# A graph network kernel: bias of layer 3 added by TensorE, factors read where they lie, signs of the sort made once

## The chip, the cores and the metric

The kernel runs on one core of one Trainium2 chip. The metric is the device time of one execution in microseconds, the median of several runs. The engines named below are TensorE (PE, its weight loads PEld), VectorE (DVE), ScalarE (ACT), GpSimd (POOL), which issues the indirect DMAs, and SyncE (SP), which issues the direct ones.

## The reference

Four graph layers on 100000 nodes of 64 features and 50000 edges, each followed by a residual sum and a layer norm:

```python
x = layernorm(x + hyperbolic_attention(x, W, c, edges))
x = layernorm(x + two_convolutions(x, src, dst, W1_1, W2_1, W1_2, W2_2))
x = layernorm(x + attention_of_4_heads(x, edges, W, att_src, att_dst, bias))
x = layernorm(x + edge_attention(x, edges, edge_attr, W, a))
```

Of these, two things matter here. A convolution of layer 2 is

```python
msg = (x[src] @ W1 + x[src] * x[dst] @ W2) / sqrt(deg_out[src] * deg_in[dst])
out = x @ W1 + segment_sum(msg, dst)
```

and layer 3 adds its `bias`, one row of 64, to every node. The kernel adds it early: with the two score columns that follow from it, the bias is a row of 66 that is added to the rows `b2`, which carry what layer 3 needs of each node and of each edge's end.

## The kernel before, in words

`gnn_kernel` calls one function per stage, and every stage ends with a barrier of all engines. `set_up` makes the weights. `order_edges` sorts the edges by source and by destination on chip and at the same time makes the first sums of all nodes. `attend_edges0` is layer 1, `convolve_edges1` (names e1) and `convolve_edges2` (names e2) are layer 2, `attend_edges` runs twice, and `finish_nodes` and `finish_edges` end layer 4. In the rows, tile names have lost their numbers, so that e1 and e2 both read as `e_`; the line tells them apart.

**The sort** (lines 381 to 1070) is a bitonic network of 16 levels and 136 steps, run twice, one order after the other; 65536 words lie as 128 rows by 512 columns. A step compares keys (`order_keys`, lines 652 to 654: a swap mask, the minima, the maxima) and then exchanges two loads by the mask (`order_loads`, lines 665 and 667: two predicated copies). The second copy needs the old low half, and ScalarE copies it ahead into `spare` (line 1001). At the start of each of the 16 levels `flip` turns the keys' signs by one bit of a Gray code: line 631 takes the bit, line 634 makes it +1 or -1, line 638 multiplies. Bits of the row number (level 10 and above) can't be compared across partitions, so there TensorE transposes keys and loads into PSUM (`turn`, lines 916 and 923) and ScalarE copies them back (`land`, lines 989, 992 and 993): key, and for each load its low half into `spare` and the whole. There are 14 such turns in a sort. Between the steps the same engines make the sums of 98 chunks of nodes, a pass of TensorE and ScalarE for each (lines 931 to 960, 1007 to 1029), in a fixed place of the program.

**e1** (lines 2412 to 2921) has 49 chunks and runs them as a software pipeline of rounds: in one round each engine works on several chunks of different age (`c0` to `c6`), in a written order. GpSimd issues 16 gathers a chunk (lines 2533 and 2536), four chunks ahead at most. VectorE's round ends with `node_heads` for the second half of a chunk (lines 2695 to 2697), which takes products of TensorE (line 2880) out of PSUM, and `node_bias` (line 2703), which adds the bias row to 16 rows of `b2` at once. TensorE makes each half of a round's products in the order y (line 2872), heads (2880), h (2888). The bias and other factors that are multiplied across a row are kept in a PSUM tile `factors`.

**e2** (lines 2923 to 3372) has the same form with 49 chunks and 8 gathers a chunk (line 3032). A round of VectorE: `norm` (3124 to 3128), `node_norm` (3168 to 3172), `running_sums` (the flags copied by line 3076, then eight sums, 3088), `x2_rows` (a copy of roots into PSUM, 3134, then 3139), `node_x3` (again a copy, 3177, then 3180), `both_parts` (3100 to 3106), `node_scores`, `y_rows` (3113), and `closing` (3151 to 3155 and the bias, 3157). TensorE's round: two turns (3315, 3306), `slot_products` (3329), `head_products` (3337), whose result `closing` waits for. ScalarE copies the turned tiles for TensorE (3221), but in its order behind the root of `node_norm` (3231).

What sets the order is the code itself: each engine's program is a list, and semaphores hold one engine for another.

```python
heads = products of x2_t with w2_pair          # TensorE, 4 a chunk half
v.tensor_tensor(rows, rows, bias...)           # VectorE, after the heads are out of PSUM
sp.wait_ge(b2_done.sem, b2_done.after(n))      # then SP stores b2
```

## Time and profile before

| | us |
|---|---|
| median of 3 runs | 7980.62 (7980.48 to 7987.24) |
| the profiled execution | 7990.91 |
| its span, first to last instruction | 7989.2 |
| busy in the span: DVE, POOL | 5563.0 (70%), 5200.0 (65%) |
| busy in the span: PE, ACT | 2985.7 (37%), 2917.5 (37%) |

The sort lies between some 72 and 1356 us of the span, e1 between 2967 and 4002, e2 between 4005 and some 4655. The shares of the whole span say little, since every stage has its own limit; each is read from its own rows.

### The profile page before, as it was taken

Reading aid. Unit: us, or ns where it says so; the run is one execution under the profiler, and the core shown is the slowest. Engines: PE = TensorE matmul, PEld = TensorE weight load, DVE = VectorE, ACT = ScalarE, POOL = GpSimd, SP = SyncE. Lnnn points to the kernel's source line nnn. Section 1 sums busy time; section 2 is a strip of 40 time slices with the busy share of each in tenths; the row PEclk is TensorE's granted clock in tenths of the full one; section 3 lists DMA queues with packets and bytes.
Section 4 is the critical chain, followed back from the end, with each engine's and each line's share of the span. In section 5 each row is a group of like instructions: output and inputs, shape, how many; then the busy total and the mean of one; then the engine's idle time right before and its main releaser. Section 6 shows DMA issues by size and latency. Waiting matters only on the chain. (4 is left out here: it accounts for less than half of the span.)

```text
span 7989.2 us, 77514 instructions
## 1 busy us (share of the span) xinstructions
PE 2985.7 (37%) x14049; PEld 2378.1 (30%) x14049; DVE 5563.0 (70%) x16528; ACT 2917.5 (37%) x6586; POOL 5200.0 (65%) x5145
## 2 busy tenths in 40 slices
PE   4776700211111116777756634454400000362322
PEld 1222200211111116666646634444300000252221
DVE  6667687877767757777879969999634444463764
ACT  3555523433333334444434436666500000121211
POOL 0003774777777767777666547777567777777677
PEclk9888855555555557888856655555555555675555
DMA  8884217111111115555579944444321111663321
GB/s 103 112 115 98 69 18 64 27 26 25 25 25 25 25 35 154 169 176 178 167 254 308 311 139 146 147 154 147 125 56 45 45 45 44 141 225 108 97 92 61
DMA packets 786583, 864.06 MB, mean 108 GB/s; under 512 B 469875, under 2 KB 483427, under 8 KB 779804
## 3 DMA queue, kind: packets, MB, share of 16 engines
q1 hardware_dynamic: 572556, 684.47, 30.1%
q0 software_dynamic: 163408, 175.42, 10.5%
q10 hardware_dynamic: 50240, 0.60, 0.6%
q14 instruction: 323, 2.65, 0.1%
q8 instruction: 56, 0.92, 0.0%
HBM read 419.15 MB, written 480.23 MB: 113 GB/s over the span
## 5 line engine op out<-in xcount | busy, mean ns | idle before, releaser
L164 POOL DMA_INDIRECT T<-slot_at,home_row x393 | 433.5, 1103 | 814.9 <-DVE home_row L728 676.1
L1244 POOL DMA_INDIRECT e_other<-X,index x392 | 426.4, 1088 | 179.2 <-issue 117.8
L1232 POOL DMA_INDIRECT e_ahead<-XA,index x392 | 417.4, 1065 | 178.8 <-issue 118.9
L3032 POOL DMA_INDIRECT e_got<-G,index x392 | 370.2, 944 | 244.1 <-issue 112.3
L1892 POOL DMA_INDIRECT e_mine<-T,index x392 | 394.6, 1007 | 203.0 <-issue 114.3
L3661 POOL DMA_INDIRECT out_rows<-e4s_out,index x392 | 419.0, 1069 | 165.3 <-issue 118.8
L2383 PE MATMUL e_turned<-ident,e_own_x 128*128 128x128 f32 x196 | 54.6, 434 | 1233.9 <-DVE e_own_x L1971 1233.9
L1904 POOL DMA_INDIRECT X<-e_row,index x392 | 421.4, 1075 | 125.3 <-issue 118.8
L3470 POOL DMA_INDIRECT rows<-X,index x392 | 398.1, 1015 | 129.9 <-issue 129.9
L1255 POOL DMA_INDIRECT XA<-e4d_sent,index x392 | 393.2, 1003 | 119.4 <-issue 118.8
L1244 POOL DMA_INDIRECT e4d_other<-X,index x392 | 375.0, 957 | 136.1 <-issue 118.2
L1895 POOL DMA_INDIRECT e_other<-T,index x392 | 384.8, 982 | 119.5 <-issue 119.5
L2533 POOL DMA_INDIRECT e_mine<-X,index x392 | 374.2, 955 | 130.6 <-issue 118.0
L2536 POOL DMA_INDIRECT e_got<-X,index x392 | 373.8, 954 | 119.5 <-issue 119.5
L2383 PEld LDWEIGHTS e_turned<-ident,e_own_x 128*128 128x128 f32 x196 | 35.0, 217 | 1244.5 <-DVE e_own_x L1971 974.8
L665 DVE COPY_PREDICATED sort_load<-sort_swap,sort_load 128x512 f32<-128x512 int32 x272 | 229.6, 844 | 247.4 <-ACT sort_spare L1001 210.2
L1703 ACT ACTIVATE e_z<-e_mine,e_share 128x64 f32<-128x64 f32 x1572 | 380.6, 333 | 36.3 <-DVE e_share L1563 36.1
L1776 PE MATMUL e_back<-w_heads,e_z_t 128*128 128x66 f32 x1600 | 321.9, 394 | 121.0 <-ACT e_z_t L1712 121.0
L1783 PE MATMUL e4d_spread<-e4d_diag,ones 128*128 128x128 f32 x2 | 0.8, 500 | 977.8 <-DVE e4d_diag L1603 977.8
L1776 PEld LDWEIGHTS e_back<-w_heads,e_z_t 128*128 128x128 f32 x1600 | 313.1, 304 | 138.5 <-ACT e_z_t L1712 107.2
L1765 PE MATMUL e_z_turned<-ident,e_z 128*128 128x128 f32 x800 | 181.0, 420 | 462.8 <-DVE e_z L1586 462.8
L1521 DVE SCALAR_TENSOR_TENSOR e_state<-e_state,e_ex,e_pay 128x64 f32<-128x64 f32 x1568 | 320.7, 278 | 0.0
(695 smaller groups left out, 13110.3 us busy)
## 6 DMA issues: line engine op xcount, KB each, us to landing
XA<-e_n_xa SPq DMA_DIRECT2D x49, 1056.0 KB, 5.2
SUMS<-e_state SPq DMA_DIRECT2D x49, 1056.0 KB
e4n_n_xa<-XA SPq DMA_DIRECT2D x49, 1056.0 KB, 5.3
X<-e_n_row SPq DMA_DIRECT2D x49, 576.0 KB
X<-pl_x SPq DMA_DIRECT2D x98, 268.0 KB, 2.2
e_n_x<-X SPq DMA_DIRECT2D x49, 536.0 KB
B<-e_n_b SPq DMA_DIRECT2D x49, 528.0 KB
e_n_b<-B SPq DMA_DIRECT2D x49, 528.0 KB, 6.7
```

Source lines behind the costliest of these rows:

```text
L164: gp.indirect_dma_start(out=words, out_offset=bass.IndirectOffsetOnAxis(ap=home_row[:, t:t + 1], axis=0), in_=slot_at[:, t:t + 1], in_offs ...
L1232: gp.indirect_dma_start(out=ahead[:, b, j, :], out_offset=None, in_=g.XA[0:SLOTS, :], in_offset=bass.IndirectOffsetOnAxis(ap=index_of(g, 0 ...
L1244: gp.indirect_dma_start(out=other[:, h, j, :], out_offset=None, in_=others[:, :], in_offset=bass.IndirectOffsetOnAxis(ap=index_of(g, s, 1, ...
L1255: gp.indirect_dma_start(out=target[:, :], out_offset=bass.IndirectOffsetOnAxis(ap=index_of(g, s, 2, n, j), axis=0), in_=sent[:, h, j, :], ...
L1703: last = a.activation(z[:, 1, j, q * D:(q + 1) * D], mine[:, h, j, 8:], ACT.Copy, scale=share[:, 1, j, q:q + 1])
L1776: last = t.matmul(back[:, j // 4, (j % 4) * (D + 2):(j % 4 + 1) * (D + 2)], lhsT=z_t[:, 2 * j + q, :], rhs=g.w_heads[:, q, :], start=(q == ...
L1892: gp.indirect_dma_start(out=mine[:, h, j, :], out_offset=None, in_=g.T0[:, :], in_offset=bass.IndirectOffsetOnAxis(ap=index_of(g, s, 0, n, ...
L1895: gp.indirect_dma_start(out=other[:, h, j, :], out_offset=None, in_=g.T0[:, :], in_offset=bass.IndirectOffsetOnAxis(ap=index_of(g, s, 1, n ...
L1904: gp.indirect_dma_start(out=g.X1[:, :], out_offset=bass.IndirectOffsetOnAxis(ap=index_of(g, s, 2, n, j), axis=0), in_=row[:, h, j, :], in_ ...
L2533: gp.indirect_dma_start(out=mine[:, h, j, :], out_offset=None, in_=g.X1[:, :], in_offset=bass.IndirectOffsetOnAxis(ap=index_of(g, s, 0, n, ...
L3470: gp.indirect_dma_start(out=g.rows[:, n * J + j, :], out_offset=None, in_=g.X3[:, :], in_offset=bass.IndirectOffsetOnAxis(ap=index_of(g, s ...
L3661: gp.indirect_dma_start(out=out_rows[:, :], out_offset=bass.IndirectOffsetOnAxis(ap=index_of(g, s, 2, n, j), axis=0), in_=out[:, h, j, :], ...
```

## The change

Three parts.

*The bias of layer 3.* `set_up` lays the bias row twice into `bias_pair`, a tile of one partition. In e1 and e2 TensorE follows each product of heads by a second one into the same PSUM columns, with a row of ones as weights and `bias_pair` as the moving operand. `node_bias`, line 3157 and the copies of the bias into PSUM are gone, and SP and TensorE wait for the step before.

*e2 without copies of flags and roots.* The running sums take their flag from `g.same`, and the two products of roots read `small` and `n_small` in SBUF. Lines 3076, 3134 and 3177 are gone.

*The sort.* The signs of all levels are made before the loop: 9 whole tiles for the column bits, in bf16, and one column for each of the 7 row bits, so that from level 10 on the flip is a multiplication by a scalar of each partition. At a turn ScalarE copies the high half of the keys and the whole loads; the low half of the keys and the kept half of the loads are read from PSUM by VectorE. Three tiles now share memory with others.

```diff
+                def level_signs():
+                    for i in range(IN_COLS):
+                        signed.done(v.tensor_scalar(bit[:, :], (gray if i else number)[:, :], max(i, 1), 1,
+                                                    ALU.arith_shift_right, ALU.bitwise_and), "bit")
+                        signed.done(v.tensor_scalar(signs[:, i, :], bit[:, :], -2.0, 1.0, ALU.mult, ALU.add), "sign")
+                    for i in range(IN_COLS, LEVELS):
+                        last = v.tensor_scalar(row_bits[:, i - IN_COLS:i - IN_COLS + 1], gray[:, 0:1], i, 1, ALU.arith_shift_right, ALU.bitwise_and)
+                    signed.done(v.tensor_scalar(row_signs[:, :], row_bits[:, :], -2.0, 1.0, ALU.mult, ALU.add), "sign")
...
                 step(v.tensor_tensor(gray[:, :], number[:, :], bit[:, :], ALU.bitwise_xor))
+                level_signs()
                 v.wait_ge(loaded, 16 * 7)
...
-                    signs.done(v.tensor_scalar(bit[:, :], (gray if i else number)[:, :], max(i, 1), 1,
-                                               ALU.arith_shift_right, ALU.bitwise_and), "bit")
-                    signs.done(v.tensor_scalar(sign[:, :], bit[:, :], -2.0, 1.0, ALU.mult, ALU.add), "sign")
-                    flipped.done(v.tensor_tensor(key[s][:, (n - 1) % 2, :], key[s][:, (n - 1) % 2, :], sign[:, :], ALU.mult))
+                    if i < IN_COLS:
+                        flipped.done(v.tensor_tensor(words, words, signs[:, i, :], ALU.mult))
+                    else:
+                        flipped.done(v.tensor_scalar(words, words, row_signs[:, i - IN_COLS:i - IN_COLS + 1], None, ALU.mult))
...
+                    if n in turns:
+                        low = net.halves(turned[:, 0:1, :], n)[0]
...
                     if n in turns:
                         v.wait_ge(landed.sem, landed.after(turns[n], "contrib"))
-                    v.wait_ge(copied.sem, copied.after(n))
+                        kept = net.halves(turned[:, 1:3, :], n)[0]
...
-                    landed.done(a.activation(key[s][:, (n - 1) % 2, :], turned[:, 0, :], ACT.Copy), "key")
+                    landed.done(a.activation(net.halves(key[s][:, (n - 1) % 2:(n - 1) % 2 + 1, :], n)[1], net.halves(turned[:, 0:1, :], n)[1], ACT.Copy), "key")
                     for w, name in enumerate(("other", "contrib")):
-                        copy = a.activation(net.kept(spare[:, w:w + 1, :], n), net.halves(turned[:, 1 + w:2 + w, :], n)[0], ACT.Copy)
                         landed.done(a.activation(load[s][:, w, :], turned[:, 1 + w, :], ACT.Copy), name)
...
-                    b2_done.done(v.tensor_tensor(rows, rows, bias.unsqueeze(1).to_broadcast([P, 2 * GROUP, D + 2]), ALU.add))
...
-                            last = t.matmul(heads[:, i // 2, (i % 2) * 2 * (D + 10):(i % 2 + 1) * 2 * (D + 10)], lhsT=x2_t[:, q, i, :],
-                                            rhs=g.w2_pair[:, :, :].rearrange("p a k -> p (a k)"), start=True, stop=True)
+                            part = heads[:, i // 2, (i % 2) * 2 * (D + 10):(i % 2 + 1) * 2 * (D + 10)]
+                            t.matmul(part, lhsT=x2_t[:, q, i, :], rhs=g.w2_pair[:, :, :].rearrange("p a k -> p (a k)"), start=True, stop=False)
+                            last = t.matmul(part, lhsT=g.ones[0:1, :], rhs=g.bias_pair[:, :, :].rearrange("p a k -> p (a k)"), start=False, stop=True)
...
-                    acc.done(v.tensor_copy(same[:, h, :], g.same[s][:, bass.ds(n * J, J)]), "flags")
-                        acc.done(v.scalar_tensor_tensor(out=state[:, h, j, :], in0=before, scalar=same[:, h, j:j + 1],
+                        acc.done(v.scalar_tensor_tensor(out=state[:, h, j, :], in0=before, scalar=g.same[s][:, n * J + j:n * J + j + 1],
...
-                    inverse_roots.done(v.tensor_copy(inverse_root[:, 0:count], small[:, 3, 0:count]))
-                                                 inverse_root[:, 0:count].unsqueeze(2).to_broadcast([P, count, D]), ALU.mult))
+                                                 small[:, 3, 0:count].unsqueeze(2).to_broadcast([P, count, D]), ALU.mult))
...
-                    close.done(v.tensor_tensor(b2[:, h, :, :], b2[:, h, :, :], bias.unsqueeze(1).to_broadcast([P, J, D + 2]), ALU.add), "b2")
```

The order of the instructions moves at two places that the prediction speaks of. The first is VectorE in the second sort, at the end of level 14 and the start of level 15 (a flip by a row bit). Before:

```order
L653 TENSOR_TENSOR sort_key<-sort_key 128x2x128
L654 TENSOR_TENSOR sort_key<-sort_key 128x2x128
L631 TENSOR_SCALAR sort_bit<-sort_gray 128x512
L634 TENSOR_SCALAR sort_sign<-sort_bit 128x512
L638 TENSOR_TENSOR sort_key<-sort_key,sort_sign 128x512
L665 COPY_PREDICATED sort_load<-sort_swap,sort_load 128x4x128
L667 COPY_PREDICATED sort_load<-sort_swap,sort_spare 128x4x128
```

With the change:

```order
L674 TENSOR_TENSOR sort_key<-sort_key 128x2x128
L675 TENSOR_TENSOR sort_key<-sort_key 128x2x128
L657 TENSOR_SCALAR sort_key<-sort_key,sort_row_signs 128x512
L689 COPY_PREDICATED sort_load<-sort_swap,sort_load 128x4x128
L691 COPY_PREDICATED sort_load<-sort_swap,sort_spare 128x4x128
L673 TENSOR_TENSOR sort_swap<-sort_turned,sort_key 128x256
L674 TENSOR_TENSOR sort_key<-sort_turned,sort_key 128x16x16
```

Two instructions have left the place between the keys and the loads, and the first keys after a turn read PSUM.

The second is TensorE in a round of e2 (`w_pair` with `x_t` are the heads). Before:

```order
L3337 MATMUL e_heads<-w_pair,e_x_t 128x148 x4
L3315 MATMUL e_turned<-ident,e_both 128x128 x8
L3306 MATMUL e_turned<-ident,e_x_c 128x128 x4
L3329 MATMUL e_result<-w_conv,e_both_t 128x64 x8
L3337 MATMUL e_heads<-w_pair,e_x_t 128x148 x4
```

With the change:

```order
L3332 MATMUL e_result<-w_conv,e_both_t 128x64 x8
L3341 MATMUL e_heads<-w_pair,e_x_t 128x148
L3342 MATMUL e_heads<-bias_pair,ones 128x148
L3341 MATMUL e_heads<-w_pair,e_x_t 128x148
L3342 MATMUL e_heads<-bias_pair,ones 128x148
L3341 MATMUL e_heads<-w_pair,e_x_t 128x148
L3342 MATMUL e_heads<-bias_pair,ones 128x148
L3341 MATMUL e_heads<-w_pair,e_x_t 128x148
L3342 MATMUL e_heads<-bias_pair,ones 128x148
```

Four products of heads have become eight, alternating, ahead of the turns of the next round.

## Rows read from the trace of the kernel before

**Rows 1.** Busy time and granted clock by stretch: e1, e2, end of the sort.

```profile
3000.00:3900.00 900.00, 632.99 (x4165) 595.31 (x4165) 705.32 (x2015) 426.72 (x789) 682.05 (x716) 0.83 0.55 169
4100.00:4500.00 400.00, 264.50 (x1183) 242.82 (x1184) 376.61 (x989) 195.73 (x330) 259.06 (x276) 0.62 0.92 311
1163.00:1356.00 193.00, 21.60 (x84) 16.01 (x84) 171.53 (x309) 83.73 (x196) 91.30 (x84) 0.50 0.85 65
```

**Rows 2.** Timeline of the sort: one step of two passes in a row.

```profile
317.83 0.20 ACT L1029 ACTIVATE node_stats<-pr_by_node 128x40 f32<-128x40 f32 x1 [6.22 <-PE pr_by_node L960]
...
327.22 0.20 ACT L1029 ACTIVATE node_stats<-pr_by_node 128x40 f32<-128x40 f32 x1 [3.22 <-PE pr_by_node L960]
```

**Rows 3.** Groups by line, DVE, 90 to 1010 us; idle time stands last.

```profile
L665 DVE COPY_PREDICATED sort_load<-sort_swap,sort_load 128x512 f32<-128x512 int32 x207 | 174.2, 841 | 233.1 <-ACT sort_spare L1001 209.7 <-ACT sort_load L993 22.9
```

**Rows 4.** Timeline of the sort's end: DVE at the start of level 15, then its turn.

```profile
1251.07 0.46 DVE L631 TENSOR_SCALAR sort_bit<-sort_gray 128x512 int32<-128x512 int32 x1
...
1252.03 0.69 DVE L638 TENSOR_TENSOR sort_key<-sort_key,sort_sign 128x512 f32<-128x512 f32 x1
1252.64 0.74 DVE L665 COPY_PREDICATED sort_load<-sort_swap,sort_load 128x512 f32<-128x512 int32 x1
...
1256.20 0.38 ACT L992 ACTIVATE sort_spare<-sort_turned 128x256 f32<-128x256 f32 x1
...
1257.16 0.72 DVE L665 COPY_PREDICATED sort_load<-sort_swap,sort_load 128x512 f32<-128x512 int32 x1 [1.45 <-ACT sort_load L993]
```

**Rows 5.** Groups by line, whole span: the gathers of e1.

```profile
L2533 POOL DMA_INDIRECT e_mine<-X,index x392 | 374.2, 955 | 130.6 <-issue 118.0 <-DVE e_state L2551 11.4 <-ACT e_xh L2803 1.2
L2536 POOL DMA_INDIRECT e_got<-X,index x392 | 373.8, 954 | 119.5 <-issue 119.5
```

**Rows 6.** Timeline of e1, DVE: first running sum of the fourth and forty-fourth chunk.

```profile
3051.63 0.29 DVE L2606 SCALAR_TENSOR_TENSOR e_state<-e_state,e_same,e_pay 128x65 f32<-128x65 f32 x1
...
3866.66 0.29 DVE L2606 SCALAR_TENSOR_TENSOR e_state<-e_state,e_same,e_pay 128x65 f32<-128x65 f32 x1
```

**Rows 7.** Groups by line, DVE, 3000 to 3900 us: where it waits in e1.

```profile
L2703 DVE TENSOR_TENSOR e_n_b<-e_n_b,e_factors 128x1056 f32<-128x1056 f32 x43 | 53.9, 1253 | 1.5
L2653 DVE TENSOR_REDUCE e_n_small<-e_n_squares 128x16 f32<-128x1024 f32 x44 | 53.7, 1220 | 62.8 <-ACT e_n_squares L2779 60.8 <-issue 2.0
L2695 DVE COPY e_n_row<-e_heads 128x64 f32<-128x64 f32 x86 | 18.7, 218 | 89.4 <-PE e_heads L2880 89.4
```

**Rows 8.** Timeline of e1, PE: heads of the two halves of one round.

```profile
3503.09 1.17 PE L2880 MATMUL e_heads<-w_pair,e_n_x_t 128*128 128x148 f32 x8
...
3509.65 2.18 PE L2880 MATMUL e_heads<-w_pair,e_n_x_t 128*128 128x148 f32 x8
```

**Rows 9.** Busy time and granted clock in that round: pause, and what follows.

```profile
3506.10:3508.50 2.40, 0.00 (x0) 0.00 (x0) 2.37 (x6) 1.79 (x3) 1.79 (x3) 1.00 0.48 140
...
3509.40:3512.70 3.30, 3.30 (x17) 3.30 (x16) 1.23 (x4) 0.00 (x0) 2.54 (x3) 0.50 0.16 29
```

**Rows 10.** Timeline of e2: one round, from closing to closing.

```profile
4405.29 0.68 DVE L3151 TENSOR_TENSOR e_b<-e_x_c,e_heads 128x512 f32<-128x512 f32 x1
...
4406.31 0.70 DVE L3157 TENSOR_TENSOR e_b<-e_b,e_factors 128x528 f32<-128x528 f32 x1
...
4410.68 3.67 PE L3329 MATMUL e_result<-w_conv,e_both_t 128*128 128x64 f32 x16 [3.42 <-ACT e_both_t L3221]
...
4412.45 0.16 DVE L3134 COPY e_factors<-e_small 128x8 f32<-128x8 f32 x1
...
4414.15 2.29 PE L3337 MATMUL e_heads<-w_pair,e_x_t 128*128 128x148 f32 x8
...
4417.47 0.68 DVE L3151 TENSOR_TENSOR e_b<-e_x_c,e_heads 128x512 f32<-128x512 f32 x1
```

**Rows 11.** Groups by line, whole span: gathers of e2 and of `finish_nodes`.

```profile
L3032 POOL DMA_INDIRECT e_got<-G,index x392 | 370.2, 944 | 244.1 <-issue 112.3 <-DVE e_state L3088 75.0 <-DVE e_state L3047 56.9
L3470 POOL DMA_INDIRECT rows<-X,index x392 | 398.1, 1015 | 129.9 <-issue 129.9
```

More of the change, by code:

```diff
@@ L320, in _ @@
                 step(v.tensor_tensor(mean_scores[:, :], mean_scores[:, :], sum3[:, :], ALU.add))
-                v.tensor_copy(g.bias[:, 0:2], bias_scores[:, :])
+                step(v.tensor_copy(g.bias[:, 0:2], bias_scores[:, :]))
+                for a in range(2):
+                    v.tensor_copy(g.bias_pair[:, a, 8:], g.bias[0:1, :])
                 v.tensor_copy(g.w_heads[:, :, 0:2], head_scores[:, :, :])
@@ L383, in order_edges @@
     STEPS = len(steps)
+    copy_at = {n: i for i, n in enumerate(n for n in range(STEPS) if n not in turns)}
     LAID = LENGTH + 9
@@ L420, in order_edges @@
         a_edge = sb("sort_a_edge", [P, 16])
-        number, gray, bit = (sb(f"sort_{q}", [P, COLS], I32) for q in ("number", "gray", "bit"))
-        sign = sb("sort_sign", [P, COLS])
+        signs, row_signs = sb("sort_signs", [P, IN_COLS, COLS], BF16), sb("sort_row_signs", [P, LEVELS - IN_COLS])
+        row_bits = sb("sort_row_bits", [P, LEVELS - IN_COLS], I32)
         turned = ps("sort_turned", [P, 3, COLS])
@@ L453, in order_edges @@
         compared = Engine(sem("sort_compared"), "swap low_key key low high")
-        copied, flipped, signs = Step(sem("sort_copied")), Step(sem("sort_flipped")), Engine(sem("sort_signs"), "bit sign")
+        copied, flipped, signed = Step(sem("sort_copied")), Step(sem("sort_flipped")), Engine(sem("sort_signed"), "bit sign")
         turned_pe, landed = Engine(sem("sort_turned_pe"), "key other contrib"), Engine(sem("sort_landed"), "key other contrib")
@@ L660, in order_loads @@
                         v.wait_ge(landed.sem, landed.after(turns[n], "contrib"))
-                    v.wait_ge(copied.sem, copied.after(n))
+                        kept = net.halves(turned[:, 1:3, :], n)[0]
+                    else:
+                        v.wait_ge(copied.sem, copied.after(copy_at[n]))
+                        kept = net.kept(spare[:, :, :], n)
                     words = net.kept(swap[:, :].unsqueeze(1), n)[:, 0].unsqueeze(1).to_broadcast(
@@ L666, in order_loads @@
                     v.wait_ge(compared.sem, compared.after(n, "low"))
-                    compared.done(v.copy_predicated(high, words, net.kept(spare[:, :, :], n)), "high")
+                    compared.done(v.copy_predicated(high, words, kept), "high")
                 def rank(s):
@@ L919, in turn @@
                     if k:
[L920 removed]
+                        t.wait_ge(compared.sem, compared.after(turn_step[k - 1], "high"))
                     for w, name in enumerate(("other", "contrib")):
@@ L3154, in closing @@
                         v.tensor_copy(g.own_a[:, bass.ds(n * J, J), :].rearrange("p (i a) k -> p i a k", i=2), part[:, :, :, 0:HEADS])
-                    close.done(v.tensor_copy(halves[0][:, :, :, 0:8], part[:, :, :, 0:8]), "row")
-                    v.wait_ge(close.sem, close.after(n, "row"))
-                    close.done(v.tensor_tensor(b2[:, h, :, :], b2[:, h, :, :], bias.unsqueeze(1).to_broadcast([P, J, D + 2]), ALU.add), "b2")
+                    close.done(v.tensor_copy(halves[0][:, :, :, 0:8], part[:, :, :, 0:8]))
                 def node_norm(c):
@@ L3334, in head_products @@
                     if begun(c, 1):
-                        t.wait_ge(close.sem, close.after(c.n - 1, "b2"))
+                        t.wait_ge(close.sem, close.after(c.n - 1))
                     for i in range(GROUP // 2):
-                        last = t.matmul(heads[:, i // 2, (i % 2) * 2 * (D + 10):(i % 2 + 1) * 2 * (D + 10)], lhsT=x2_t[:, i, :],
-                                        rhs=g.w2_pair[:, :, :].rearrange("p a k -> p (a k)"), start=True, stop=True)
+                        part = heads[:, i // 2, (i % 2) * 2 * (D + 10):(i % 2 + 1) * 2 * (D + 10)]
+                        t.matmul(part, lhsT=x2_t[:, i, :], rhs=g.w2_pair[:, :, :].rearrange("p a k -> p (a k)"), start=True, stop=False)
+                        last = t.matmul(part, lhsT=g.ones[0:1, :], rhs=g.bias_pair[:, :, :].rearrange("p a k -> p (a k)"), start=False, stop=True)
                     m3.done(last)
```

73 lines of the change are left out of this document (32 added, 41 removed).

## The prediction, as made before the result was known

> **What bounds the kernel now.** The whole span says little, so I read it by stage. The table of stretches comes first: in 900 us of e1 the busiest engine is POOL with 682.05 us, nobody above 80%, and TensorE has a granted clock of 0.83; in 400 us of e2 DVE is busy for 376.61 us, 94%, and TensorE's clock is 0.62; in the last 193 us of the sort DVE has 171.53 us [rows 1]. So each part of the change falls on a stage with another limit, and three places must be costed.
>
> In the sort before 1010 us I looked at the timeline: the same pass of nodes runs at 317.83 and again at 327.22, 9.39 us apart [rows 2], and in the groups by line DVE stands idle for 209.7 us before its loads, waiting for ScalarE's `spare` copy, which waits in its program behind those passes [rows 3]. There the ring of TensorE and ScalarE sets the pace, and what DVE saves is mostly waited away. Only the end, where DVE is the bound, pays fully.
>
> In e1 the gathers of GpSimd are the bound, or nearly: the two groups hold 374.2 + 373.8 us busy and 130.6 + 119.5 us before them, 998.1 us for 49 chunks or 20.4 us a chunk [rows 5]. The first running sum of a chunk comes at 3051.63 and, 40 chunks on, at 3866.66: 20.38 us a round [rows 6]. Gathers and compute ring go at one pace; both are tight.
>
> In e2 the timeline of one round goes from closing at 4405.29 to closing at 4417.47, 12.18 us [rows 10], and DVE has almost no gaps. I read the same round from TensorE: slot products from 4410.68 for 3.67 us, heads from 4414.15 for 2.29 us, done at 4416.44, one us ahead of the closing that needs them. So DVE leads by one us only.
>
> **The sort.** At the start of a level DVE now takes a bit, makes the sign and multiplies: L631 starts at 1251.07 and the next line at 1252.64 [rows 4], 1.57 us. One multiplication is left. For the 7 row bits it is an operation by a scalar of each partition, nearest to L631 itself (0.46 us); so about 1.1 us is saved. For the 9 column bits it reads a bf16 tile; the nearest row is the old product, 0.69 us (0.88 saved; bounds 0.69 and 0.46). At a turn ScalarE copies less: the second load's landing was 0.38 us of `spare` (L992) plus the load, all on the path from 1256.20 to L665 at 1257.16 [rows 4]. One such copy, about 0.3 us net, leaves the path; reading PSUM on DVE may give back between none and all of it, so 0 to 0.38 is the bound, and I take 0.28. After 1010 us there are 4 starts of level with a turn behind them (1.08 + 0.28 each, 5.4) and 4 turns back (1.1): −6.5 us. Before, 28 flips and 20 turns lie mostly under the passes; in full they would give some 26 + 6 = 32 us, under the passes nothing. I take −5, the nearer to the idle row. Making the signs beforehand, 27 small DVE operations of at most 0.69 us, lies in the wait for the edges' attributes at the beginning, which is cover for up to some 10 us; if that were gone it costs up to 9. Sort: **−11** (−3 to −25).
>
> **Set-up.** Two small copies and a wait more: nearest row is the 0.16 us copy [rows 10], so **+0.5**.
>
> **e1.** Removed from DVE: the bias over 16 rows, 1253 ns [rows 7], 49 times, 61 us of work. But DVE waits there: 62.8 us for ScalarE's squares before 44 reduces, 1.4 us a round, and 89.4 us for TensorE's heads, 2.1 us a round [rows 7]. DVE only waits longer: zero. The store of `b2` starts 1.3 us earlier, which nobody waits for. Added on TensorE: 8 products a round, 4 behind each half's heads. Half A's heads took 1.17 us, half B's 2.18 us for the same 8 records [rows 8]: the clock stood at 1.00 up to a pause of 2.4 us with no matmul in it, and at 0.50 behind it [rows 9], the upper and the lower of TensorE's two levels (2.4 and 1.2 GHz). The new products of half A fill half of that pause and cost nothing. Those of half B lie on the ring (products, evacuation, next half), and there the two clocks are the two bounds: at the low one the half grows by 2.18 us, at the high one 16 records take 2.34 us where 8 took 2.18, +0.16 us. I take the high one, since it was the pause after which the clock was low, and the pause shrinks. Then e1 stays with the gathers: **0** (+0 to 2.2 us a round).
>
> The cheap assumption in this is that a product with one row of weights costs what one with 128 rows does. The trace of before has no such product; the bounds are zero and a full one, and I take the full one. The Trainium skill, "TensorE: Matmul & The Clock Gate", section "Step-by-step: what each phase is for", speaks for that: the time of a weight load follows the number of columns, and the rows don't matter. No run here shows it yet.
>
> **e2.** Removed from DVE: L3157, 0.70 us [rows 10], of which I count 0.62, since DVE's rows overlap by some 0.08 (L638's 0.69 us from 1252.03 run past the next start, 1252.64) [rows 4]; and three copies like L3134, 0.16 us [rows 10], at 0.2 with the wait behind each: 1.22 us of DVE's 12.18, so its bound falls to 10.96. Added to TensorE's chain, between heads and closing: 4 products, 2.29 us as the clock is now, or 1.17 us at the high level [rows 8]. That eats DVE's lead of 1 us. Its chain runs from closing to closing: the slot products start 5.39 us behind the closing (4410.68 against 4405.29), 4.77 when L3157 is gone ahead of them; then 3.47 (to 4414.15) + 2.29 + 2.29 = 8.05 us at the low clock, and some 0.1 to the closing: 12.92 us, +0.75 a round. With the high clock all through it is 3.47/2 + 2.34 = 4.1 us, and DVE's 10.96 is the bound: −1.2 a round. The clock in e2 is 0.62 [rows 1], between the two, with more work for TensorE now in the same round. I take the middle, 11.95 us, −0.2 × 49 = **−10** (−59 to +37).
>
> DVE's two products of roots now read both inputs in SBUF, while POOL gathers. Nearest row: gathers took 944 ns in e2 and 1015 ns in `finish_nodes` [rows 11], 71 ns more × 8 = 0.6 us a chunk. POOL's 7.55 + 2.3 us (112.3 us of issue over 392) becomes 10.4 us: still below 10.96, so it costs nothing. The Trainium skill, "SBUF — State Buffer", section "SBUF: two separate sides", has a harder rule: an operation of DVE with two SBUF inputs and one of GpSimd that reads SBUF lock each other out for the whole instruction. By it POOL could lose the time of both products in each round, 1.9 us (they are as wide as L3151 and L2703, 0.68 and 1.25 us, an estimate), for 11.8 us a round and −19 us in e2 at best, where the sum has −10, and rival B below could not come; no row of e2 shows it, since there the roots lay in PSUM.
>
> **The sum.** −11 + 0.5 + 0 − 10 = −20.5 us. The profiled execution took 7990.9 us, 10.3 above the median, since its span is 7989.2; against it that is 7970.4, and against the median of 7980.6 it is **7960**. What a measurement can tell from no change here is about 0.2%, 16 us.
>
> **The rivals.** *B, DVE alone bounds e2.* TensorE's added work raises the share of time at the high clock, its chain falls below DVE's, and all of the 1.22 us is kept: −60 in e2, −11 in the sort, **7910**. For it: DVE at 94%, the clock of 1.00 in e1 with a similar load. Against: slot products wait on ScalarE's copies, a pause each round like the one that precedes the low clock in e1; and POOL is then within half a us.
>
> *C, the ring of e1 gets longer: slower.* Half B's new products run at the low clock, 1.0 to 2.2 us a round that DVE and ScalarE wait for (DVE's 2.1 us wait for heads grows); over 46 full rounds +46 to +101, and e2 at the low clock adds up to 37. With 46 and about 14 of e2's less the sort's 11, **8030**. For it: clock and wait of [rows 7 to 9], and rings as slow as the gathers. Against: gathers are ahead by up to four chunks, and the pause is filled. It decides from about +0.8 us a round in e1: 37 us, the 20.5 of the sum and the 16 that can be told from no change.
>
> *D, the change does nothing that shows.* The sort's flips before 1010 us are hidden, e2 breaks even as DVE's time goes to waiting for heads: **7978**. For it: 209.7 us of idle time in [rows 3], one us of lead in [rows 10].
>
> **How the numbers follow.** The forecast 0.38, B 0.17, C 0.22, D 0.23. Faster by over 0.2%: below 7965, B and most of the forecast, 0.50. Slower: above 7996, C and little else, 0.23. Within: 0.27. The range goes from B's 7910, where part of B is left out, to C's 8030, whose upper half is left out.
>
> **What would show it.** In the sort the flip stands alone between keys and loads, and the stretch after 1010 us is about 6 us shorter. In e1 rounds stay at 20.4 us and the two halves of heads and bias take 2.3 us each; if the second takes 4.4 us and a round over 21 us, C is right. In e2 the closing waits for the last bias product, a round of 12.0 us: with no wait and 11.0 us B is right, with a round of 12.9 us the clock has not risen. POOL's gathers in e2 above 1.1 us would show the lock. The forecast is wrong if e1's length changes by more than 10 us either way, or e2's by more than 30.

## The result and the profile after

The changed kernel takes 8217.9 us (median of 4 runs, 8213.8 to 8220.1) against 7983.4 us for the kernel before on the same chip: ratio 1.0293, 95% interval 1.0275 to 1.0311. It is 2.9% slower, 235 us. The forecast was 7960 and the range ended at 8030.

Where it went is seen when the span is cut at the first and last instruction of each stage (profiled executions, us):

| | before | after | difference |
|---|---|---|---|
| sort and lay-out, end | 1374.6 | 1354.0 | −20.6 |
| e1 | 1039.3 | 1202.2 | +162.9 |
| e2 | 652.6 | 741.4 | +88.8 |
| everything else | | | −8.4 |
| span | 7989.2 | 8211.9 | +222.7 |

So both stages with the new products lost, and the sort gained. The busy time by stretch answers to [rows 1]. Columns: PE, PEld, DVE, ACT, POOL busy (count), granted clock, DMA share, GB/s.

```profile
4250.00:4550.00 300.00, 259.19 (x962) 199.43 (x961) 225.58 (x568) 130.94 (x220) 193.11 (x186) 0.55 0.82 277
3000.00:3900.00 900.00, 779.04 (x4334) 655.23 (x4333) 577.37 (x1751) 381.23 (x701) 608.38 (x641) 0.81 0.49 151
```

TensorE was busy 70% of e1 and is now at 87%; in e2 it went from 66% to 86%, at a lower clock, 0.55 for 0.62. DVE fell in both, POOL in e1. TensorE has become the busiest engine of both stages. The groups of DVE show the same as a wait: in front of the first read of the heads in e1 (98 reads in the whole stage; the 86 of [rows 7] had 89.4 us) and in front of the closing of e2.

```profile
L2715 DVE COPY e_n_row<-e_heads 128x64 f32<-128x64 f32 x98 | 21.5, 219 | 287.6 <-PE e_heads L2896 287.6
L3158 DVE TENSOR_TENSOR e_b<-e_x_c,e_heads 128x512 f32<-128x512 f32 x50 | 34.4, 687 | 161.2 <-PE e_heads L3342 161.2
```

161.2 us over 49 rounds is 3.3 us a round, where TensorE used to be done a microsecond ahead of the closing [rows 10]. What TensorE does in that time is in the timeline of e1 at the high clock, where the granted clock is 1.00. One row here is one product, which leaves two records in fp32; `128*128` or `1*128` is its weight (rows by columns), `128x148` or `1x148` what is moved through it:

```profile
3499.11 0.52 PE L2895 MATMUL e_heads<-w_pair,e_n_x_t 128*128 128x148 f32 x2
3499.56 0.51 PE L2896 MATMUL e_heads<-bias_pair,ones 1*128 1x148 f32 x2
3500.00 0.52 PE L2895 MATMUL e_heads<-w_pair,e_n_x_t 128*128 128x148 f32 x2
3500.45 0.51 PE L2896 MATMUL e_heads<-bias_pair,ones 1*128 1x148 f32 x2
```

Starts are 0.445 us apart. In [rows 8] eight records, four products of the same 148 columns, take 1.17 us at this clock, and the row behind them in the trace of before starts 1.00 us after the first (3503.09): 0.25 us a product.

```profile
3504.09 1.05 PE L2888 MATMUL e_h_of<-w_pair,e_n_x_t 128*128 128x128 f32 x8
```

In e2, at the low clock (0.50), a product takes 0.79 us:

```profile
4516.04 0.81 PE L3341 MATMUL e_heads<-w_pair,e_x_t 128*128 128x148 f32 x2
4516.78 0.86 PE L3342 MATMUL e_heads<-bias_pair,ones 1*128 1x148 f32 x2
4517.57 0.86 PE L3341 MATMUL e_heads<-w_pair,e_x_t 128*128 128x148 f32 x2
4518.36 0.86 PE L3342 MATMUL e_heads<-bias_pair,ones 1*128 1x148 f32 x2
...
4522.31 1.97 PE L3318 MATMUL e_turned<-ident,e_both 128*128 128x128 f32 x8
```

From the first heads (4516.04) to the next turn it is 6.3 us, where the four products before took 2.29 us [rows 10]. Not only the bias products are dear: the heads between them, unchanged, have become as dear. So what was added is not the price of one more product alone; something happens between the two kinds.

### The profile page after: what moved, and what is told of

Read it like the earlier page. It is cut to its first block and busy times, and to the rows that moved or that the text cites. A ratio compares the mean times of both kernels' runs of the same rounds, so it can differ in the third digit from the quotient of the medians.

```text
span 8211.9 us, 79490 instructions
## 1 busy us (share of the span) xinstructions
PE 3484.0 (42%) x15233; PEld 2654.0 (32%) x15233; DVE 5421.3 (66%) x16243; ACT 2898.2 (35%) x6530; POOL 5222.9 (64%) x5146
## 3 DMA queue, kind: packets, MB, share of 16 engines
q14 instruction: 280, 2.29, 0.1%
## 5 line engine op out<-in xcount | busy, mean ns | idle before, releaser
L3044 POOL DMA_INDIRECT e_got<-G,index x392 | 406.9, 1038 | 318.6 <-issue 110.2
## 6 DMA issues: line engine op xcount, KB each, us to landing
X<-e_n_row SPq DMA_DIRECT2D x49, 576.0 KB
```

What stands on the lines that cost most here:

```text
L3044: gp.indirect_dma_start(out=got[:, h, j, :], out_offset=None, in_=g.G2[:, :], in_offset=bass.IndirectOffsetOnAxis(ap=index_of(g, s, 1, n, ...
```

## The experiments

All runs are of kernels derived from the changed one, unless said otherwise. Lengths of stages are those of the profiled execution, the clock is the one granted between 4250 and 4550 us of the span (0.61 in the kernel before), and ratios go by the kernel before on the same chip in the same session.

| run | median, us | ratio (95%) | e1 | e2 | clock in e2 |
|---|---|---|---|---|---|
| the change | 8217.9 | 1.0293 (1.0275 to 1.0311) | 1202.2 | 741.4 | 0.55 |
| vector_bias | 7949.3 | 0.9950 (0.9933 to 0.9966) | 1034.9 | 625.5 | 0.67 |
| rows_128 | 7945.1 | 0.9937 (0.9920 to 0.9953) | 1038.0 | 613.2 | 0.76 |
| grouped | 7989.8 | 0.9997 (0.9987 to 1.0007) | 1054.5 | 641.9 | 0.59 |
| bf16_bias | 7923.2 | 0.9911 (0.9894 to 0.9927) | 1045.6 | 589.7 | 0.70 |
| rows_64 | 8143.9 | one run | 1115.0 | 735.6 | 0.55 |
| rows_65 | 7958.0 | one run | 1038.2 | 627.6 | 0.67 |
| sort_only | 7981.8 | 0.9979 (0.9969 to 0.9988) | 1035.8 | 652.6 | 0.64 |
| mixed | 7916.7 | 0.9896 (0.9881 to 0.9911) | 1035.4 | 593.8 | 0.70 |
| grouped_128 | 7943.3 | 0.9940 (0.9924 to 0.9957) | 1040.5 | 613.1 | 0.76 |
| roots_psum | 7921.1 | 0.9912 (0.9895 to 0.9928) | 1032.9 | 600.8 | 0.70 |
| bias_first | 7899.3 | 0.9891 (0.9875 to 0.9908) | 1036.5 | 576.0 | 0.67 |

### The bias taken back to VectorE

```diff
-                            t.matmul(part, lhsT=x2_t[:, q, i, :], rhs=g.w2_pair[:, :, :].rearrange("p a k -> p (a k)"), start=True, stop=False)
-                            last = t.matmul(part, lhsT=g.ones[0:1, :], rhs=g.bias_pair[:, :, :].rearrange("p a k -> p (a k)"), start=False, stop=True)
+                            last = t.matmul(part, lhsT=x2_t[:, q, i, :], rhs=g.w2_pair[:, :, :].rearrange("p a k -> p (a k)"), start=True, stop=True)
...
+                        node_bias(c5)
```

and the same in e2, where line 3157 of the kernel before comes back.

> The changed kernel with the bias of layer 3 added by VectorE again in e1 and e2; the sort and the copies of e2 as changed. Theory P (the bias products on TensorE are the whole loss): e1 comes back from 1202 to about 1039 us and e2 from 741 to 652 or below, since the removed copies leave VectorE some 0.6 us a round: 7935 to 7966 us, faster than before by 0.2 to 0.6%. Rival R (reading flags and roots in SBUF is part of the loss in e2, since POOL's gathers there went from 944 to 1038 ns each): the gathers stay above 1000 ns and e2 above 665 us, 7975 or more.

7949.3 us. e1 is back at 1034.9 and e2 at 625.5, 27 us below the kernel before: theory P. Removing the copies is worth 27 / 49 = 0.55 us a round, of which the prediction counted 0.6 on VectorE. R was half right: the gathers did stay long (1009 ns), but it is not they that set the length of e2.

### 128 rows in place of one

```diff
-                    v.tensor_copy(g.bias_pair[:, a, 8:], g.bias[0:1, :])
+                    v.tensor_copy(g.bias_pair[0:1, a, 8:], g.bias[0:1, :])
...
-                            last = t.matmul(part, lhsT=g.ones[0:1, :], rhs=g.bias_pair[:, :, :].rearrange("p a k -> p (a k)"), start=False, stop=True)
+                            last = t.matmul(part, lhsT=g.ones[:, :], rhs=g.bias_pair[:, :, :].rearrange("p a k -> p (a k)"), start=False, stop=True)
...
-        g.bias, g.bias_pair = early("bias", [P, D + 2]), early("bias_pair", [1, 2, D + 10])
+        g.bias, g.bias_pair = early("bias", [P, D + 2]), early("bias_pair", [P, 2, D + 10])
```

> The changed kernel with a weight of 128 rows of ones and a bias tile of 128 rows of which all but the first are zero: the same number of products, same columns, same place. Theory M (a product of one row between products of 128 rows is what costs: two records of heads and two of bias took 0.89 us where four records of heads alone took 0.58 us at the high clock, and 1.58 for 1.09 at the low one): the heads and the bias of one half shrink from 3.6 to about 2.4 us in e1 and from 6.3 to 4.4 or less in e2, the total to 8020 to 8060 us. Rival A (a product that adds into the columns just written must wait for them): nothing changes, 8205 to 8230. Rival S (any four more float32 products cost this much here): nothing changes either.

7945.1 us, a ratio of 0.9937 where the change has 1.0293: 3.6% of the time of before, some 285 us (273 between the two medians, which are of two sessions), for zeros added to an operand. The same alternation of the same columns, at the high clock (first two rows) and at the low one:

```profile
3505.21 0.41 PE L2895 MATMUL e_heads<-w_pair,e_n_x_t 128*128 128x148 f32 x2
3505.46 0.41 PE L2896 MATMUL e_heads<-bias_pair,ones 128*128 128x148 f32 x2
...
3526.51 0.70 PE L2896 MATMUL e_heads<-bias_pair,ones 128*128 128x148 f32 x2
3527.00 0.70 PE L2895 MATMUL e_heads<-w_pair,e_n_x_t 128*128 128x148 f32 x2
```

0.25 and 0.49 us from start to start, where one row had 0.445 and 0.79. So a change between 1 and 128 rows costs 0.19 us at the high clock and 0.30 at the low one. A and S fall: products still add into the columns just written, and there are as many of them. The weight loads (PEld) show where the change sits, first in the changed kernel, then here:

```profile
3500.00 0.30 PEld L2895 LDWEIGHTS e_heads<-w_pair,e_n_x_t 128*128 128x128 f32 x2 [0.15 <-issue]
```

```profile
3505.08 0.32 PEld L2895 LDWEIGHTS e_heads<-w_pair,e_n_x_t 128*128 128x128 f32 x2
```

Behind a product of one row the load of the heads starts together with its product (3500.00); behind one of 128 rows it starts 0.13 us ahead of it (3505.08 for 3505.21), while the product before still runs.

In a round of e2 there are 8 changes, 8 × 0.30 = 2.4 us; the stage is (741.4 − 613.2) / 49 = 2.6 us a round shorter. In e1 16 changes make 3.0 to 4.8; the stage is 3.35 a round shorter. The gain went 75 us beyond M's range: e1 is back at the length it had before (1038.0 for 1039.3), and TensorE's clock rose:

```profile
4250.00:4550.00 300.00, 211.48 (x1171) 205.23 (x1172) 274.64 (x692) 159.98 (x268) 214.88 (x209) 0.76 0.97 335
3000.00:3900.00 900.00, 685.09 (x4890) 648.03 (x4889) 659.34 (x1991) 432.48 (x800) 682.32 (x715) 0.87 0.56 171
```

More records than with the change (1171 for 962 in the 300 us of e2), in less busy time.

### Heads first, bias behind them

```diff
                         for i in range(GROUP // 2):
...
-                            t.matmul(part, lhsT=x2_t[:, q, i, :], rhs=g.w2_pair[:, :, :].rearrange("p a k -> p (a k)"), start=True, stop=False)
-                            last = t.matmul(part, lhsT=g.ones[0:1, :], rhs=g.bias_pair[:, :, :].rearrange("p a k -> p (a k)"), start=False, stop=True)
+                            t.matmul(part, lhsT=x2_t[:, q, i, :], rhs=g.w2_pair[:, :, :].rearrange("p a k -> p (a k)"), start=i % 2 == 0, stop=False)
+                        for i in range(GROUP // 2):
+                            part = heads[:, i // 2, (i % 2) * 2 * (D + 10):(i % 2 + 1) * 2 * (D + 10)]
+                            last = t.matmul(part, lhsT=g.ones[0:1, :], rhs=g.bias_pair[:, :, :].rearrange("p a k -> p (a k)"), start=False, stop=i % 2 == 1)
```

> The changed kernel with the four products of heads first and the four bias products of one row behind them, so that the kind changes once in a half and no product adds into columns that the product before it wrote. M: most of the extra is gone, 8020 to 8080 us. A: also gone, about the same; the run with 128 rows tells M and A apart. S: nothing changes, 8205 to 8230.

7989.8 us, less than M expected and level with the kernel before. Eight records of one row, one behind another, cost hardly more than eight of 128:

```profile
3506.67 1.17 PE L2895 MATMUL e_heads<-w_pair,e_n_x_t 128*128 128x148 f32 x8
3507.77 1.27 PE L2898 MATMUL e_heads<-bias_pair,ones 1*128 1x148 f32 x8
3508.97 1.16 PE L2905 MATMUL e_h_of<-w_pair,e_n_x_t 128*128 128x128 f32 x8
```

From start to start the heads take 1.10 us and the bias 1.20, 0.30 us above the 2.0 of sixteen equal records, for two changes (the end of the second falls on the row behind). Inside a group the records of either kind follow each other by 0.126 us in this trace. It is the change of rows that costs, not the one row. But e2 is 29 us longer than with 128 rows, at a clock of 0.59 for 0.76. The next run separates that.

### The same order with 128 rows

> Four products of heads and then four of the bias, as in the run 'grouped', but with a weight of 128 rows, so that no change of rows is left. In 'grouped' two changes a half remain; e2 took 642 us at a granted clock of 0.59, where the run with 128 rows in alternation took 613 at 0.76. Theory K (the products of one row also leave the clock low, and that is the rest of the loss): e2 comes to 605 to 620 us, the clock to 0.70 or more, the total to 7935 to 7955. Rival O (the order, heads first and bias last, is what lengthens e2): e2 stays at 635 or more, the total at 7975 or more.

The edit is that of the two runs above together. 7943.3 us, e2 613.1, as in alternation: the order is worth nothing, O falls. The stretches of e2, first of grouped, then of grouped_128:

```profile
4250.00:4550.00 300.00, 252.49 (x1148) 226.96 (x1147) 267.41 (x678) 154.90 (x260) 217.96 (x211) 0.59 0.96 330
```

```profile
4250.00:4550.00 300.00, 210.86 (x1171) 204.42 (x1170) 273.95 (x695) 156.72 (x265) 209.88 (x205) 0.76 0.97 336
```

Nearly as many records, the same order, 41.6 us more busy time with one row. Two changes of 0.30 us a round, some 26 rounds in the stretch, are 16 us of it; the rest goes with the clock. So TensorE, busy 84% of the time, was granted 0.59 where half of the records of heads and bias had one row, and 0.76, busy 70%, where all had 128. Whether it is the single row or the pauses at the changes that went with the lower clock, this pair does not tell; the next runs bear on it.

### From which number of rows

> The changed kernel with a weight of 64 rows of ones and a bias tile of 64 rows, all but the first zero. In the traces so far, a record that follows one of another number of rows starts 0.22 us behind it at the high clock, and the next 0.23, where records of one kind follow each other by 0.125. Theory D (any difference of the number of rows costs): as with one row, 8200 to 8230, pairs of kinds 0.45 us apart. Theory G (only so few rows that they fill a part of the array cost; half of it may be such a part): 64 rows cost, 8200 or more. Theory F (fewness itself, the cost falls with the rows): in between, 8050 to 8150.

> The same with 65 rows. D: 8200 to 8230. G: no cost, as with 128 rows, 7935 to 7960, pairs of kinds 0.25 us apart. F: in between, near the run of 64 rows.

The edit is that of rows_128, with 64 and 65 for 128. At the high clock, e1; first 64 rows, then 65:

```profile
3504.95 0.52 PE L2895 MATMUL e_heads<-w_pair,e_n_x_t 128*128 128x148 f32 x2
3505.40 0.52 PE L2896 MATMUL e_heads<-bias_pair,ones 64*128 64x148 f32 x2
3505.85 0.52 PE L2895 MATMUL e_heads<-w_pair,e_n_x_t 128*128 128x148 f32 x2
```

```profile
3502.41 0.41 PE L2895 MATMUL e_heads<-w_pair,e_n_x_t 128*128 128x148 f32 x2
3502.66 0.41 PE L2896 MATMUL e_heads<-bias_pair,ones 65*128 65x148 f32 x2
3502.91 0.42 PE L2895 MATMUL e_heads<-w_pair,e_n_x_t 128*128 128x148 f32 x2
```

0.45 us apart with 64 rows, 0.25 with 65: a step of a single row, theory G. D and F fall by the run with 65. The total with 64 rows, 8143.9 us, lies where F had it, below G's 8200: the price of a change is the same as with one row, but e1 ran at a granted clock of 0.89 and took 1115 us, where the change had 0.81 in the same 900 us and took 1202. With equal pauses, more rows went with more clock in e1; in e2 both stood at 0.55. The run with 65 rows has no such pauses, and it can be held against 128 rows. The stretch of e1 with 64 rows, then that of e2 with 65:

```profile
3000.00:3900.00 900.00, 759.24 (x4646) 629.44 (x4645) 623.87 (x1897) 408.93 (x754) 662.21 (x694) 0.89 0.53 163
```

```profile
4250.00:4550.00 300.00, 233.63 (x1144) 226.19 (x1144) 266.77 (x677) 154.90 (x261) 214.77 (x207) 0.67 0.96 328
```

In e2 it had 0.67 where 128 rows had 0.76 in both of their runs, and took 627.6 us for 613; in e1 the two hardly differ (0.86 and 0.87). So the number of rows shows twice, in the price of a change and, without any pause, in the clock that was granted in e2. The second rests on one execution for 65 rows, taken on another chip than those for 128; `mixed`, `bf16_bias` and `roots_psum`, which have the same bias products in e2, had 0.70 on three chips.

The Trainium skill, "TensorEngine Tiling (Array Packing)", section "Tiling Modes", lists 128, 64 and 32 rows as modes of the array and says that "Changing tiling mode (not just tile) drains the TensorE". It gives no price and does not say that a plain product of few rows is such a mode; if it is one, the traces agree: 0.19 and 0.30 us a change with 1 and 64 rows, nothing with 65. What goes on inside TensorE no trace here shows.

### The bias in bf16

```diff
-                    v.tensor_copy(g.bias_pair[:, a, 8:], g.bias[0:1, :])
+                    v.tensor_copy(g.bias_pair[0:1, a, 8:], g.bias[0:1, :])
+                    step(v.tensor_copy(g.bias_pair[32:33, a, 8:], g.bias[32:33, :]))
+                    step(v.tensor_tensor(g.bias_pair[32:33, a, 8:], g.bias[32:33, :], g.bias_pair[32:33, a, 8:], ALU.subtract))
...
-                            last = t.matmul(part, lhsT=g.ones[0:1, :], rhs=g.bias_pair[:, :, :].rearrange("p a k -> p (a k)"), start=False, stop=True)
+                            last = t.matmul(part, lhsT=g.ones_16[:, :], rhs=g.bias_pair[:, :, :].rearrange("p a k -> p (a k)"), start=False, stop=True)
...
+        g.bias, g.bias_pair = early("bias", [P, D + 2]), early("bias_pair", [P, 2, D + 10], BF16)
+        g.ones_16 = early("ones_16", [P, P], BF16)
```

> The changed kernel with the bias as two bf16 rows (the rounded value and what is left of it) of a tile of 128 rows, with a weight of ones in bf16: one pass in place of two, the same columns. M: four more records a half in place of eight, each no dearer than one of heads: 0.6 us more a half at the high clock, 7960 to 8010 us. A: four stalls in place of eight remain, 8080 to 8130. S: the cost is half as large, about 8090.

7923.2 us, below M's range; A and S, dearer still, fall. With one pass for two, e2 takes 589.7 us, 63 less than before. That is what the prediction's rival B gave e2 (−60): with cheap products on TensorE, VectorE's shorter list all but sets the round; the last experiment finds a little more. In e1 it brings nothing (1045.6 us).

### The sort alone

The kernel before, with `order_edges` of the change.

> The kernel before with the change of the sort alone. The sort's section ended at 1374.6 us in the trace of before, at 1354.0 in that of the change and at 1369 to 1376 in the four runs since, which have the same sort on another chip. Theory W (the flips before 1010 us are mostly waited away, the end pays): 3 to 25 us faster, likeliest 11 to 15, and the stretch from 1163 us to the end is some 6 us shorter than before's. Rival H (all of it is hidden): within 3 us.

Median 7981.8 against 7997.4 us: 16 us faster, by the interval 10 to 25. H falls; the size is W's. The parts are seen in the changed kernel at the start of level 15 and its turn, beside [rows 4]:

```profile
1233.78 0.49 DVE L657 TENSOR_SCALAR sort_key<-sort_key,sort_row_signs 128x512 f32<-128x512 f32 x1
1234.19 0.74 DVE L689 COPY_PREDICATED sort_load<-sort_swap,sort_load 128x512 f32<-128x512 int32 x1
...
1238.47 0.72 DVE L689 COPY_PREDICATED sort_load<-sort_swap,sort_load 128x512 f32<-128x512 int32 x1 [1.22 <-ACT sort_load L1016]
```

The flip takes 0.41 us to the next start, for 1.57; from the first load to the first load behind the turn it is 4.28 us, for 4.52. The prediction had 1.08 and 0.28 as gains; they are 1.16 and 0.24.

Of where the gain lies W had one half. The same step of the second sort, in the trace of before and in that of the change:

```profile
958.23 0.42 DVE L652 TENSOR_TENSOR sort_swap<-sort_key 128x256 int32<-128x256 f32 x1
```

```profile
944.10 0.42 DVE L673 TENSOR_TENSOR sort_swap<-sort_key 128x256 int32<-128x256 f32 x1
```

14 us are gained before 1010 us, where W took the flips to be mostly waited away (10 in the trace of the sort alone), and some 6 behind it, as W had it: 20.6 at the end of the section, 1354.0 for 1374.6.

In the run of the sort alone the section ends at 1373.4 us, only 1.2 before that of the kernel before. Waits in its last stretch, 1230 to 1355 us (engine, line, releaser, sum, times, longest):

```profile
DVE sort_load L686 <- ACT sort_spare L1020: 10.3, 6, 2.9
DVE sort_load L686 <- ACT sort_load L1013: 4.4, 3, 1.6
DVE pl_x L771 <- DMA pl_x<-in_x: 3.8, 2, 3.3
DVE sort_swap L670 <- ACT sort_key L1010: 3.6, 2, 3.2
ACT pl_x L1062 <- DMA pl_x<-in_x: 13.1, 7, 2.6
```

The kernel before had 7.7 us of waits of VectorE there, and no wait of VectorE or ScalarE for the rows of nodes. `pl_x<-in_x` is a load of SP; its queue carries some 65000 packets under 512 B of other tables in these 125 us as well. The queue's packets and share in this stretch, before and in this run:

```profile
q1 hardware_dynamic: 69308, 8.08, 89.9%
```

```profile
q1 hardware_dynamic: 66791, 7.81, 110.1%
```

So here the end of the section waits for transfers of node rows. Whether the faster sort brings this about is not shown. No run took the transfers away, and the two profiled executions, 7990.9 and 7988.7 us, are of two sessions whose medians of the kernel before are 14 us apart; this pair of traces cannot show where the 16 us lie, and the kernel before may have the same waits here. The change, with the same sort, had no such wait and 82.8% in its own trace (end at 1354.0); vector_bias and mixed had 106.5 and 103.0%, and all the later traces end at 1369 to 1376.

### VectorE in e1, bf16 in e2

> The changed kernel with the bias added by VectorE in e1 (as before) and by bf16 products of 128 rows in e2. e1 as in the run with VectorE's bias, 1035 us where bf16 took 1045.6; e2 as in the bf16 run, 590: about 7913 us, 1.0% faster than before. Rival: the 10 us of e1 are the scatter of one profiled execution, and it is the same as the bf16 run, 7923 us.

The edits of vector_bias in e1 and of bf16_bias in e2. 7916.7 us; e1 takes 1035.4 us as expected, e2 593.8. By the ratios (0.9896 and 0.9911, the intervals overlap) it can't be told from bf16_bias.

### Roots back in PSUM

```diff
+                    inverse_roots.done(v.tensor_copy(inverse_root[:, 0:count], small[:, 3, 0:count]))
+                    v.wait_ge(inverse_roots.sem, inverse_roots.after(n))
...
+                    n_inverse_roots.done(v.tensor_copy(n_inverse_root, n_small[:, 3, :, :].rearrange("p q j -> p (q j)")))
+                    v.wait_ge(n_inverse_roots.sem, n_inverse_roots.after(n))
```

> The run 'mixed' with the two copies of roots into PSUM put back, so that the two products of roots in e2 read one input in SBUF and one in PSUM, as before; flags and bias as in 'mixed'. Theory L (two inputs in SBUF slow the gathers of GpSimd: 944 ns in e2 before, 1009 to 1038 in all runs since): the gathers come back to 940 to 960 ns, and as VectorE is the bound of e2, its two copies cost 0.4 us a round: e2 some 15 to 20 us longer, 7930 to 7940. Rival (the gathers became longer because rounds are closer, or by the flags): they stay above 1000 ns. If e2 does not get longer, the lock had cost as much as the copies.

The gathers of e2, in mixed and here:

```profile
L3054 POOL DMA_INDIRECT e_got<-G,index x392 | 403.3, 1029 | 171.7 <-issue 118.9 <-DVE e_state L3068 52.5 <-DVE e_state L3107 0.3
```

```profile
L3055 POOL DMA_INDIRECT e_got<-G,index x392 | 369.9, 944 | 196.4 <-issue 115.3 <-DVE e_state L3069 51.3 <-DVE e_state L3108 29.8
```

Theory L: 944 ns to the nanosecond, so the two products with both inputs in SBUF are what slows them, by 85 ns × 8 = 0.68 us a round. (bias_first, on the same chip as this run and with both inputs in SBUF, has 1021 ns.) The prediction had 0.6 from the nearest row. VectorE's products themselves did not change (1253 ns for the long one in both). The rule of the Trainium skill that the prediction cited ("SBUF — State Buffer", section "SBUF: two separate sides") has the direction right here; of the 1.9 us that the prediction worked out from it for a full block 0.68 was seen. The gathers are shorter here and e2 is not: it became 7 us longer, not 15 to 20 (7921.1 us in all, for 7930 to 7940). The copies partly fell into a wait for TensorE, which shrank by 7 us (18.8 to 11.9); whether the slower gathers had cost e2 a few us besides, this run does not tell.

### The bias written ahead

```diff
+                def bias_products(c):
+                    if begun(c, 1):
+                        t.wait_ge(close.sem, close.after(c.n - 1))
+                    for i in range(2):
+                        t.matmul(heads[:, i, 0:4 * (D + 10)], lhsT=g.ones_16[:, :], rhs=g.bias_pair[:, :, :].rearrange("p a k -> p (a k)"), start=True, stop=False)
...
+                        last = t.matmul(part, lhsT=x2_t[:, i, :], rhs=g.w2_pair[:, :, :].rearrange("p a k -> p (a k)"), start=False, stop=i % 2 == 1)
...
                         turn_x2(c[5], n)
+                        bias_products(c[5])
                     if c[3]:
                         slot_products(c[3], n)
```

> The run 'mixed' with e2's bias written first: two bf16 products of 296 columns, one to a bank, ahead of the slot products, where TensorE waits for ScalarE's copies, and the heads are added to them. Theory Q (TensorE's last products are the wait that is left in e2: 0.36 us a round before the closing): that wait goes, e2 is 10 to 18 us shorter, 7898 to 7907. Rival V (VectorE alone bounds e2 now, at 10.7 us a round): within 5 us of 'mixed', 7912 to 7922.

7899.3 us, the lowest median of all, 1.1% below the kernel before. e2 takes 576.0 us, 18 less than mixed: theory Q. The wait of the closing, in mixed and here:

```profile
L3168 DVE TENSOR_TENSOR e_b<-e_x_c,e_heads 128x512 f32<-128x512 f32 x50 | 34.1, 682 | 19.1 <-PE e_heads L3352 18.8
```

```profile
L3168 DVE TENSOR_TENSOR e_b<-e_x_c,e_heads 128x512 f32<-128x512 f32 x50 | 33.9, 677 | 7.7 <-PE e_heads L3355 7.7
```

The products lie where TensorE waited anyway, ahead of the slot products:

```profile
4417.04 0.41 PE L3349 MATMUL e_heads<-bias_pair,ones 128*128 128x296 bf16 x2
4420.46 3.68 PE L3342 MATMUL e_result<-w_conv,e_both_t 128*128 128x64 f32 x16 [3.00 <-ACT e_both_t L3234]
```

The wait accounts for 11 of the 18 us; the rest lies at the start and the end of the stage. A round now takes 10.7 us, V's bound, so little is left to TensorE. In the totals the intervals of this run and of mixed overlap (0.9891 and 0.9896); what is shown is the stage.

## Why the prediction was wrong

**The step that failed** is the price of an added product: "a product with one row of weights costs what one with 128 rows does. The trace of before has no such product; the bounds are zero and a full one, and I take the full one." The upper bound was no bound. A full product is 0.25 us at the high clock and 0.49 at the low one; next to products of 128 rows, one of 1 row also takes two changes with it, one before and one behind: 0.25 + 2 × 0.19 = 0.63 and 0.49 + 2 × 0.30 = 1.09 us. Run rows_128 shows that exactly this was wrong: with the price that the prediction took, the same change is 0.6% faster than before, 7945 us. The rows that it read were all of 128 rows, so no price for a mixture could be read from them, and the range should have been left open upwards there.

One neighbour of two kinds does stand in the trace of before, in the sort's passes over the nodes, at the high clock:

```profile
315.57 1.02 PE L952 MATMUL pr_summed<-pr_x_squares,stat 128*10 128x512 f32 x2
316.43 1.02 PE L952 MATMUL pr_summed<-pr_y_squares,stat 128*10 128x512 f32 x2
317.38 0.41 PE L960 MATMUL pr_by_node<-ident,pr_sums 10*128 10x10 f32 x4
```

Two records of 128 rows take 0.86 us to the next start, and 0.95 where one of 10 rows follows. These 0.09 us were the only sign ahead of the run that a change of rows has a price; they are about half of the 0.19 that it came to.

**Rival C had the right path and the wrong cause.** The ring of e1 became longer, VectorE's wait for heads grew, e2 was added at the low clock. But C's reason in e1 was the low clock, and it was the changes of rows. C priced the ring at 1.0 to 2.2 us a round in e1; it was 163 / 49 = 3.3, and in e2 1.8 a round where the low-clock case had 0.75. Of the signature asked for, rounds over 21 us came (23 to 24), a second half of 4.4 us did not: both halves took 3.5 to 3.8 us in the rounds read, at the high clock that the forecast had assumed. The clock of e1 had hardly moved (0.81 for 0.83).

**e1, removal:** right. With the bias on VectorE (1034.9) or on TensorE with 128 rows (1038.0) e1 takes the same as before within 5 us; VectorE's 61 us of work were free. That the gathers set the pace there fits, but no run made them faster.

**e2, removal:** right. Copies −27 us (vector_bias), and all of it with cheap products −63 (bf16_bias): rival B's −60; with the bias written ahead −77. The middle that the forecast took, 11.95 us a round, was close to rows_128 (11.3 over the steady rounds); it needed the price it assumed. Even with that price the forecast, −20 us, would have been short: rows_128 is 50 us faster than before, since e2 gains 39 us there, not 10.

**Sort:** −11 predicted, −16 measured, within its −3 to −25. The split was wrong: it had 5 before 1010 us and 6.5 behind, where the change's trace has 14 and 6. **POOL's gathers:** 0.6 us a chunk predicted, 0.75 in the changed kernel (1038 ns) and 0.68 by roots_psum. The row it was taken from, of another stage, has a cause that no run looked for, so the closeness is in part luck; and the sign asked for, gathers above 1.1 us, would have missed it.

## What to carry to other kernels

A product of TensorE has a number of rows, those of its weight, and here it paid to give neighbours the same one: 1 or 64 rows among products of 128 were dear, 65 or 128 were not, and padding the rows with zeros up to 128 gained 3.6%. Before a small operation is put among large ones, look in the trace for a place where two such kinds already follow each other, if only in another stage; where none is, the price of a full operation is no upper bound. And a constant that is to be added to a product can be written into PSUM first, in a pause, so that it never stands between the last operand and the reader.

## What the runs showed that was not expected

A change between 1 or 64 and 128 rows costs 0.19 us at the high clock and 0.30 at the low one; between 65 and 128 rows it costs nothing (0.25 us from start to start for both kinds). With the same order of products and 84% of the time busy, TensorE was granted 0.59 in e2 with one-row products and 0.76, at 70% busy, with 128 rows; with 65 rows in alternation, where no change costs anything, it was granted 0.67. VectorE's products with two inputs in SBUF lengthen a gather of GpSimd from 944 to 1029 ns and are not lengthened themselves. Not settled: how much of the lower clock with one-row products comes from the rows and how much from the pauses at the changes, what TensorE does in a change, and how much of the sort's gain the transfers of its end take back.
